# Second layer's beginning moved into the last feed-forward batch, and the final function, product, sum and store done group by group

## The chip, the core and the metric

The kernel runs on one core of a Trainium2 chip. Its engines are TensorE (PE, with its weight loads PEld), VectorE (DVE), ScalarE (ACT), GpSimd (POOL) and SyncE (SP, which issues most DMAs). Each engine works through its own queue in order, and engines wait for each other on semaphores. The metric is the device time of one execution in microseconds (us); lower is better.

## What is computed

Two blocks are computed on an input `x` of 8 x 512 x 128, float32. Each adds to `x` a product of a first function and the Silu of a second:

```python
x = L0_attn_x
xn = _layernorm(x, axis=-1)
s = _L0_attn_ref(xn, ...)            # a selective scan, 16 states
g = _silu(_L0_ffn_ref(xn, ...))      # two layers: local attention (window 64), then a gated feed-forward
x = x + s * g
xn = _layernorm(x, axis=-1)
s = _L1_attn_ref(xn, ...)            # token mixing by two small networks
g = _silu(_L1_ffn_ref(xn, ...))      # attention over positions, then 8 experts, the best 2 gated in
x = x + s * g
```

The two layers of `_L0_ffn_ref` are the same function with other weights, one after the other. Each shifts half of the channels by one token, projects to queries, keys and values, normalises and rotates queries and keys, attends locally, and then runs layer norm, an up-projection, Gelu and a down-projection. The last line of the program, `x + s * g` of the second block, is the part that the change calls final function (the Silu), product and sum.

## The kernel before

**First block.** Layer l of the gating network and half l of the scan states run together, in one rolling pattern over 8 batches (`turn`, lines 772, 1055, 1436 and 2042). A batch has four tiles of 128 tokens; a step of the pattern is one tile of attention and two scan states. Within the steps TensorE projects keys and queries (`project`, L1905) and values (`values`, L1910), transposes them (`turn_qk`, L1919), forms scores (L2064), weighs values (L1943) and multiplies by the scan weights (L1968, L2070); VectorE scans, takes maxima (L1442) and rotates queries; ScalarE squares (L980), exponentiates and copies PSUM banks to SBUF (L986, L991); GpSimd takes powers (L685) and rotates keys (L695 to L699). After the eight batches a second loop over batches runs the feed-forward part (`ffn`, lines 1115, 1512 and 2118): up-products (L2124, L2125), Gelu (L1119), the gate product on VectorE (L1522), down-products (L2132) and the sum into `state` (L1527).

**Between the layers** all engines meet (`meet`, line 322: each engine drains, counts itself, and waits for all others). Then SyncE moves the first batch of `state` into `hpad`, shifted, and loads the feed-forward weights of layer 1 (L574 to L576). TensorE waits for all nine weight loads, projects keys and queries of the first tile, transposes the scan weights (`turn_wbc`, L1975) and multiplies the norm's offset by the up-weights (`b1_products`, L1981). VectorE scales the rotary tables (L1351), sums squares (L1300), norms the key (L1307), rotates the query and scales the up-weights (L1355). GpSimd zeroes (L708 to L712), takes powers and rotates the key. Then they meet again, and the pattern starts with `values` (L1910).

**Second block.** After the token mixing come the experts, in eight groups g = 2m + h of four tiles of 128 tokens each (m is the block of positions, h the half of the batches). Per expert e TensorE forms two up-products (L2302) two experts ahead and a down-product of expert e - 2 (L2311); ScalarE applies Gelu (L1236) and VectorE adds the result, weighted, to `e_acc` (L1798). Among these stand the pieces that prepare the next group: GpSimd stages its attention output (`stage`: a copy, L849, and a sum, L853), TensorE transposes it at expert 2 (`turn_att`, L2216), projects it (L2222), transposes its norm (L2228) and routes it (L2234). The order on each engine is written out by hand. On GpSimd it is, per group:

```python
if ahead:
    stage(g + 1, m if h == 0 else m + 1, 1 - h)
if pos:
    products_qk(m + 1, h)
if ahead:
    e_rstd_of(g + 1)
if pos:
    products_pv(m + 1, h, range(h * HALF, (h + 1) * HALF))
store(g, m, h)
```

`store` (L864) waits for the last expert of g and copies `e_acc` into the key's place in `qkv`. After all eight groups the engines meet once more; then ScalarE applies Silu to four blocks (L1261), VectorE multiplies (L1863) and adds (L1865) each, and SyncE stores each (L632).

Of the kernel before, what the change touches and what calls it, by code (L numbers as in the profile page):

```python
# [22 lines left out]
ALU = mybir.AluOpType  # L23
# [3 lines left out]
P = 128  # L27
# [48 lines left out]
def build(nc, I, out):  # L76
    with ExitStack() as ctx:
# [75 lines left out]
        layer_end = cut.at  # L153
        hpad = cut(WIN + SEQ)
        squares = cut(2, HEADS * HD)
# [8 lines left out]
        vals = cut(MT, HEADS * HD)  # L164
        edge = cut(MT, HEADS * HD)
        probs = cut(2, PAIRS, KEYS)
# [25 lines left out]
        cut.at = layer_end  # L192
        f_stats = cut(MT, 6)
        f_mv = cut(MT, 2)
        f_var = cut(MT)
        f_rstd = cut(MT)
        f_h = cut(SEQ)
        f_hn = cut(MT, P)
        f_hnT = cut(SEQ)
# [110 lines left out]
        fin = cut(2, NB, P)  # L310
        fo = cut(2, NB, P)
# [44 lines left out]
        NLW = 9  # L356
# [191 lines left out]

        QUARTERS = 4

# [7 lines left out]
        def _(sp):  # L558
# [14 lines left out]
            def load_ffn(l):  # L573
                sp.dma_start(w1[:, :, 0:HID], I["L0_ffn_w1"][l].rearrange("p (c n) -> p c n", c=2)).then_inc(layer_weights_loaded, 16)  # L574
                sp.dma_start(w2[:, 0:FT - 1], I["L0_ffn_w2"][l, 0:(FT - 1) * P].rearrange("(t p) n -> p t n", p=P)).then_inc(layer_weights_loaded, 16)
                sp.dma_start(w2[0:HID - (FT - 1) * P, FT - 1], I["L0_ffn_w2"][l, (FT - 1) * P:HID]).then_inc(layer_weights_loaded, 16)  # L576
# [9 lines left out]
            load_ffn(0)  # L586
# [4 lines left out]

            def first_shift(l):
                sp.wait_ge(tokens_padded.sem, l + 1)
                shift(0)
# [17 lines left out]
            first_shift(0)  # L612
            copy_edges(0)
            meet(sp, "sp", 1)
            load_attention(1)
            meet(sp, "sp", 2)
# [10 lines left out]
            for nth in range(5, 7):  # L627
                meet(sp, "sp", nth)
            out_v = out.rearrange("b (m p) d -> p m b d", p=P)
            for m in range(MT):  # L630
                sp.wait_ge(z_final_done.sem, z_final_done.at(m, 1))
                sp.dma_start(out_v[:, m], fo[:, m % 2]).then_inc(z_stored[m % 2], 16)  # L632
            for s in z_stored:
                sp.wait_ge(s, 16 * MT // 2)
# [3 lines left out]
        def _(pool):  # L638
# [117 lines left out]
            for l in range(LAYERS):  # L756
                it0 = l * NB
                if l:
                    pad()
                    pad_tokens()  # L760
# [4 lines left out]
                    meet(pool, "pool", 3)  # L765
# [42 lines left out]
                meet(pool, "pool", l * 3 + 2)  # L808
# [104 lines left out]

            def group(m, h, ahead, pos, first=False):
# [14 lines left out]
                store(g, m, h)  # L929
# [8 lines left out]
            meet(pool, "pool", 6)  # L938
# [3 lines left out]
        def _(act):  # L942
# [66 lines left out]
            def copy_wbc(l, k):  # L1009
                act.wait_ge(wbc_turned.sem, wbc_turned.at(l, k + 1))  # L1010
                act.activation(wbc.rearrange("p h s k -> p (h s k)")[:, k * 512:(k + 1) * 512], bank[2 + k % 2][:, :], ACT.Copy).then_inc(wbc_copied.sem, 1)
# [27 lines left out]
            for l in range(LAYERS):  # L1039
                it0 = l * NB  # L1040
                if l:
                    square(it0, 0, 0)
                    square(it0, 0, 1)
                    for k in range(4):
                        copy_wbc(l, k)
                    meet(act, "act", 3)
# [68 lines left out]
                def ffn(b, it, nxt):  # L1115
# [14 lines left out]
                ffn(NB - 1, it_last, False)  # L1130
                meet(act, "act", l * 3 + 2)
# [92 lines left out]
            def group(m, h, ahead, pos, first=False):  # L1224
                g = m * 2 + h
                step = FIRST_STEP if first else STEP
                for e in range(EXP):
# [12 lines left out]
                    if ahead:  # L1240
# [16 lines left out]
            meet(act, "act", 6)  # L1257

            for m in range(MT):
                v = qkv[:, m, :, P:2 * P]  # L1260
                act.activation(v, v, ACT.Silu).then_inc(z_silu_done.sem, 1)  # L1261
# [3 lines left out]
        def _(dve):  # L1265
# [78 lines left out]
            def scale_rotary(l):  # L1344
                dve.wait_ge(layer_weights_loaded, 16 * NLW * (l + 1))
# [1029 lines left out]
```

## Time and profile before

| | us |
|---|---|
| median of 3 runs | 1557.12 (1556.15 to 1558.0) |
| profiled execution, whole | 1556.9 |
| profiled execution, span of instructions | 1555.2 |
| mean granted TensorE clock | 0.973 |

A row of the timeline gives the start, the length, engine, line, operation, output and input, how many instructions, and in brackets how long the engine had been idle and who released it. A row of the chain of waits gives start, length and what the end of the program was waiting for then. Ends of products on TensorE are modelled, so the length of a merged row holds the drain of its last one.

### The profile page before, as it was taken

How to read it: one execution, taken by the hardware profiler on the slowest of the kernel's cores; microseconds unless marked ns; L12 is line 12 of the kernel's file. 1: busy time of each engine (PE TensorE's matmuls, PEld its weight loads, DVE VectorE, ACT ScalarE, POOL GpSimd, SP SyncE). 2: the span in 40 equal slices, each digit the busy share in tenths (PEclk: the TensorE clock that was granted, in tenths of full speed). 3: DMA queues.
4: the chain of work that ended last, by engine and by line, in shares of the span. 5: the costliest groups of instructions: out<-in, count | busy, mean ns of one | idle time of the engine just before them, and what ended most of it. 6: DMA issues, size and time to landing. Idle time of an engine off the chain costs nothing.

```text
span 1555.2 us, 31798 instructions
## 1 busy us (share of the span) xinstructions
PE 1445.2 (93%) x10076; PEld 901.6 (58%) x10076; DVE 1235.0 (79%) x2719; ACT 887.0 (57%) x2111; POOL 967.7 (62%) x1021
## 2 busy tenths in 40 slices
PE   4799999999989599999999989899999998999995
PEld 2366666666644356666666654544555566677764
DVE  5699999999976299999999976556666778888964
ACT  3678778778733278778778753323333443344443
POOL 5699999999921389999999941233324455343510
PEclk9899999999999699999999999799999999999998
DMA  5001101111110111010011032000000000000001
GB/s 148 14 23 28 30 20 30 24 24 24 26 56 0 27 25 32 21 30 22 19 30 30 21 103 69 1 0 1 0 0 0 1 1 0 1 1 0 0 1 54
DMA packets 35677, 36.52 MB, mean 23 GB/s; under 512 B 6208, under 2 KB 25751, under 8 KB 35607
## 3 DMA queue, kind: packets, MB, share of 16 engines
q1 hardware_dynamic: 35524, 35.62, 8.9%
q8 instruction: 37, 0.61, 0.2%
q14 instruction: 34, 0.27, 0.1%
q10 hardware_dynamic: 82, 0.02, 0.0%
HBM read 14.66 MB, written 2.10 MB: 11 GB/s over the span
## 4 chain that ended last, share of the span: by engine, by line
PE 73%; DVE 16%; issue 4%; POOL 3%; ACT 2%; DMA 1%; ACTq 0%; DVEq 0%; POOLq 0%; SPq 0%; PEldq 0%
PE bank L1905 8%; PE bank L1968 7%; PE bank L2070 7%; PE bank L1943 4%; PE bank L2311 4%; PE bank L1919 4%; PE bank L1910 4%; PE bank L2302 4%; PE bank L1927 4%; PE bank L1961 3%; PE bank L2064 3%; PE bank L2124 3%; PE bank L2132 3%; PE bank L2125 3%; PE bank L2174 3%
## 5 line engine op out<-in xcount | busy, mean ns | idle before, releaser
L1069 ACT ACTIVATE scratch<-bank,big,scratch 128x128 f32<-128x128 f32 x512 | 229.8, 462 | 35.8 <-DVE big L1444 35.8
L685 POOL TENSOR_TENSOR scratch<-scratch,pow_half 128x8 f32<-128x8 f32 x128 | 212.1, 1657 | 11.6 <-POOL scratch L681 2.0
L991 ACT ACTIVATE scratch<-bank 128x512 f32<-128x512 f32 x192 | 114.9, 599 | 126.1 <-PE bank L1910 103.8
L770 POOL TENSOR_TENSOR big<-big 128x512 f32 (+1 forms) x128 | 163.9, 1280 | 2.9 <-DVE big L1462 2.5
L1236 ACT ACTIVATE scratch<-bank,scratch 128x512 f32<-128x512 f32 x128 | 82.0, 685 | 135.5 <-PE bank L2311 114.1
L1455 DVE TENSOR_TENSOR_SCAN big<-big,bank 128x512 f32<-128x512 f32 x128 | 155.6, 1216 | 2.3
L1905 PE MATMUL bank<-scratch 128*128 128x512 f32 x256 | 141.1, 635 | 15.3 <-DMA scratch<-in_L_ffn_w 8.7
L2311 PEld LDWEIGHTS bank<-scratch 128*128 128x128 f32 x1024 | 123.9, 194 | 29.6 <-issue 23.2
L1968 PE MATMUL bank<-big,scratch 128*128 (+1 forms) x256 | 132.5, 599 | 0.0
L2070 PE MATMUL bank<-big,scratch 128*128 (+1 forms) x256 | 131.1, 594 | 0.0
L2311 PE MATMUL bank<-scratch 128*128 128x128 f32 x1024 | 125.4, 278 | 5.1 <-DVE rot_raw L1798 3.2
L2302 PE MATMUL bank<-scratch 128*128 128x512 f32 x256 | 119.9, 601 | 3.5 <-ACT scratch L1236 2.2
L1448 DVE SCALAR_TENSOR_TENSOR bank<-bank,scratch,big 128x512 f32<-128x512 f32 x128 | 96.6, 755 | 28.7 <-PE bank L1968 28.7
L1798 DVE SCALAR_TENSOR_TENSOR rot_raw<-bank,scratch,rot_raw 128x128 f32<-128x128 f32 x256 | 71.4, 343 | 45.9 <-PE bank L2311 44.8
L1069 ACT ACTIVATION_READ_ACCUMULATOR scratch<-bank,big,scratch 128x1 f32 x512 | 106.5, 208 | 0.0
L1919 PEld LDWEIGHTS bank<-ident,scratch 128*128 128x128 f32 x512 | 62.6, 143 | 75.8 <-issue 33.9
L1300 DVE TENSOR_REDUCE scratch<-scratch 128x8 f32<-128x512 f32 x128 | 87.2, 681 | 17.3 <-ACT scratch L980 16.0
L1462 DVE SCALAR_TENSOR_TENSOR big<-bank,scratch,big 128x512 f32<-128x512 f32 x128 | 96.1, 751 | 2.4
L1442 DVE TENSOR_REDUCE bank<-bank 128x4 f32<-128x512 f32 x128 | 88.8, 694 | 10.0 <-PE bank L2064 5.3
L814 POOL TENSOR_SCALAR scratch<-scratch 128x4 f32<-128x4 f32 x32 | 6.2, 193 | 139.5 <-DVE scratch L1571 138.9
L1152 ACT ACTIVATE scratch<-bank,scratch 128x512 f32<-128x512 f32 x92 | 63.2, 687 | 49.7 <-PE bank L2174 49.7
L980 ACT ACTIVATE scratch<-bank 128x512 f32<-128x512 f32 x128 | 76.9, 602 | 25.3 <-PE bank L1905 25.3
(252 smaller groups left out, 3436.4 us busy)
## 6 DMA issues: line engine op xcount, KB each, us to landing
scratch<-scratch SPq DMA_DIRECT2D x112, 128.0 KB, 2.3
big<-in_L_attn_x SPq DMA_DIRECT2D x16, 256.0 KB, 4.5
scratch<-in_L_attn_W SPq DMA_DIRECT2D x4, 512.0 KB
scratch<-big SPq DMA_DIRECT2D x16, 128.0 KB, 2.2
out<-scratch SPq DMA_DIRECT2D x4, 512.0 KB, 3.2
scratch<-big SPq DMA_DIRECT2D x16, 127.8 KB, 2.3
scratch<-in_L_ffn_wqkv SPq DMA_DIRECT2D x2, 768.0 KB
scratch<-in_L_attn_h_w SPq DMA_DIRECT2D x4, 256.0 KB
```

The costliest lines, as they stand in the source:

```text
L685: pool.tensor_tensor(rnorm[:, m % 2, h8], sumsq_c[:, h8], pow_half[:, 0:HEADS], ALU.pow).then_inc(rnorm_done.sem, 1)
L770: pool.tensor_tensor(batch(y_all, b), batch(y_all, b), ch[:, s % 2], ALU.add).then_inc(y_added.sem, 1)
L991: ins = act.activation(out_ap, in_ap, ACT.Copy)
L1069: ins = act.activation(probs[:, eo, r], bank[4 + eo][:, r * KEYS:(r + 1) * KEYS], ACT.Exp, scale=rnorm[:, m % 2, HEADS + h:HEADS + h + 1], ...
L1448: dve.scalar_tensor_tensor(out=bank[6][:, :], in0=bank[6][:, :], scalar=abc[:, 1, s:s + 1], in1=batch(u_all, b), op0=ALU.add, op1=ALU.mult ...
L1455: dve.tensor_tensor_scan(hs, abar[:, s % 2], bank[6][:, :], 0.0, ALU.mult, ALU.add).then_inc(scan_done.sem, 1)
L1905: pe.matmul(bank[w][:, :], hpad[:, WIN + t * P:WIN + (t + 1) * P], wqkv[:, w], start=True, stop=True).then_inc(proj_filled.sem, 1)
L1919: ins = pe.transpose(bank[w][:, r * P:(r + 1) * P], t[:, 0, r * P:(r + 1) * P], ident[:])
L1968: pe.matmul(bank[6][:, :], wbc[:, 0, s % NSH], xt0[:, at], start=True, stop=True).then_inc(scan_b_filled.sem, 1)
L2070: pe.matmul(bank[7][:, :], wbc[:, 1, s], batch(xt0, b), start=True, stop=True).then_inc(scan_c_filled.sem, 1)
L2302: pe.matmul(bank[2 + n % 4][:, :], m_up[:, e, f * P:(f + 1) * P], e_zT[:, h], start=True, stop=True).then_inc(e_up_filled.sem, 1)
L2311: ins = pe.matmul(bank[6 + x % 2][:, i * P:(i + 1) * P], e_hid[:, x % 2, f, i * P:(i + 1) * P], m_dn[:, x, f], start=(f == 0), stop=(f == 1))
```

## The change

- The working memory is laid out anew, so that only `squares`, `vals` and `probs` of the attention share space with the feed-forward part; `hpad` is free during the feed-forward part.
- In the last feed-forward batch of layer 0 (`lead`), TensorE projects keys and queries of the first tile of layer 1 ahead of the up-products, and transposes the scan weights ahead of the last down-product, into banks 7, 2, 3 and 4; ScalarE squares ahead of its Gelus; VectorE scales the rotary tables and sums squares at the beginning, norms the key after the second gate product and rotates the query after the third.
- SyncE loads the attention weights and up-weights of layer 1 after the attention of layer 0, and shifts the first batch as soon as its feed-forward sum is done. It alone waits for all engines at the end of the layer (the others count themselves with `leave`), then loads the down-weights and copies edges.
- `b1_products` and the scaling of the up-weights stay behind the layer's end; the wait for their result moves behind the first `values` and `turn_qk`.
- In the experts, ScalarE applies the Silu of group g - 1 between experts 3 and 4 of group g; GpSimd multiplies and adds group g - 1 in place after `store(g)`; SyncE stores eight halves instead of four blocks. The last group isn't stored by GpSimd: VectorE counts each of its four tiles, ScalarE applies Silu to each straight from `e_acc`, and VectorE multiplies and adds. The last meeting point goes.

```diff
@@ SyncE
             copy_edges(0)
             meet(sp, "sp", 1)
             load_attention(1)
+            load_up(1)
+            sp.wait_ge(f_added.sem, f_added.at(0, 1))
+            shift(0)
             meet(sp, "sp", 2)
-            first_shift(1)
-            load_ffn(1)
+            sp.wait_ge(layer_weights_loaded, 16 * (NLW + NLW_EARLY))
+            load_down(1)
+            copy_edges(1)
             meet(sp, "sp", 3)
-            copy_edges(1)
-            meet(sp, "sp", 4)
...
+            for g in range(2 * MT):
+                m, h = g // 2, g % 2
+                sp.wait_ge(z_final_done.sem, z_final_done.at(g, 1))
+                sp.dma_start(out_v[:, m, h * HALF:(h + 1) * HALF], qkv[:, m, h * HALF:(h + 1) * HALF, P:2 * P]).then_inc(z_stored[g % 2], 16)
@@ GpSimd
                 if l:
                     pad()
-                    pad_tokens()
                     rsqrt(it0, 0, 0)
                     rotate_k(it0, 0)
                     sum_q(it0, 0)
                     rsqrt(it0, 0, 1)
-                    meet(pool, "pool", 3)
...
+            def finish_group(g, m, h):
+                wait_alone(pool, z_silu_done.sem, z_silu_done.at(g, 1))
+                z = z_slot(m, h)
+                pool.tensor_tensor(z, z, of_group(s_out, m, h), ALU.mult).then_inc(z_product_done.sem, 1)
+                wait_alone(pool, z_product_done.sem, z_product_done.at(g, 1))
+                pool.tensor_tensor(z, z, of_group(x1, m, h), ALU.add).then_inc(z_final_done.sem, 1)
+
...
-                store(g, m, h)
+                if ahead:
+                    store(g, m, h)
+                if not first:
+                    finish_group(g - 1, m if h else m - 1, 1 - h)
@@ ScalarE
-                def ffn(b, it, nxt):
+                def ffn(b, it, nxt, lead=False):
+                    if lead:
+                        square(it + 1, 0, 0)
+                        square(it + 1, 0, 1)
...
+            def z_silu(g, m, h):
+
+                act.wait_ge(e_stored.sem, e_stored.at(g, 1))
+                z = z_slot(m, h)
+                act.activation(z, z, ACT.Silu).then_inc(z_silu_done.sem, 1)
...
+                    if not first and e == 3:
+                        z_silu(g - 1, m if h else m - 1, 1 - h)
+                if not ahead:
+                    act.activation(pexp[:, 0, 0:1], pow_half[:, 0:1], ACT.Silu)
+                    for i in range(MT):
+                        act.wait_ge(e_y_added.sem, e_y_added.at(g, EXP + i))
+                        act.activation(z_slot(m, h, i, 1), e_acc[:, h, i:i + 1], ACT.Silu).then_inc(z_silu_done.sem, 1)
@@ VectorE
                     copy_columns(l)
-                    scale_rotary(l)
-                    sum_squares(it0, 0, 0)
-                    sum_squares(it0, 0, 1)
-                    norm_k(it0, 0)
-                    dve.wait_ge(rot_scaled.sem, rot_scaled.at(l, 6))
-                    rotate_q(it0, 0)
                     scale_w1(l)
-                    meet(dve, "dve", 3)
...
-                def ffn(b, it, nxt, later):
+                def ffn(b, it, nxt, later, lead=False):
+                    if lead:
+                        scale_rotary(l + 1)
+                        sum_squares(it + 1, 0, 0)
+                        sum_squares(it + 1, 0, 1)
...
+                        if j == 1 and lead:
+                            norm_k(it + 1, 0)
+                            dve.wait_ge(rot_scaled.sem, rot_scaled.at(l + 1, 6))
+                    if lead:
+                        rotate_q(it + 1, 0)
...
+            n, g = MT - 1, 2 * MT - 1
+            dve.wait_ge(z_final_done.sem, z_final_done.at(g - 1, 1))
+            for i in range(HALF):
+                z = z_slot(n, 1, i, 1)
+                dve.wait_ge(z_silu_done.sem, z_silu_done.at(g, i + 1))
+                dve.tensor_tensor(z, z, of_group(s_out, n, 1, i, 1), ALU.mult).then_inc(z_product_done.sem, 1)
+            for i in range(HALF):
+                z = z_slot(n, 1, i, 1)
+                dve.wait_ge(z_product_done.sem, z_product_done.at(g, i + 1))
+                ins = dve.tensor_tensor(z, z, of_group(x1, n, 1, i, 1), ALU.add)
+            ins.then_inc(z_final_done.sem, 1)
@@ TensorE
-                if l:
-                    pe.wait_ge(layer_weights_loaded, 16 * NLW * (l + 1))
-                    project(it0, 0, 1)
-                    project(it0, 0, 0)
-                    for k in range(4):
-                        turn_wbc(l, k)
-                    b1_products(l)
-                    meet(pe, "pe", 3)
                 pe.wait_ge(wbc_copied.sem, wbc_copied.at(l, 4))
-                pe.wait_ge(b1_added.sem, b1_added.at(l, 1))
                 ring0 = [0]
                 values(it0, ring0, 0)
                 turn_qk(it0, 0, 1)
+                if l:
+                    pe.wait_ge(f_added.sem, f_added.at(it0 - 1, 1))
+                    b1_products(l)
+                pe.wait_ge(b1_added.sem, b1_added.at(l, 1))
...
+                    if lead:
+                        pe.wait_ge(layer_weights_loaded, 16 * (NLW * (l + 1) + NLW_EARLY))
+                        project(it + 1, 0, 1)
+                        project(it + 1, 0, 0)
                     for j in range(FT):
...
+                        if j == FT - 1 and lead:
+                            for k in range(4):
+                                turn_wbc(l + 1, k)
                         ins = pe.matmul(bank[6][:, :], w2[:, j], f_act[:, j], start=(j == 0), stop=(j == FT - 1))
```

## Rows read from the trace of the kernel before

**Rows 1.** The page, busy time of each engine, share of the span, instructions.

```profile
PE 1445.2 (93%) x10076; PEld 901.6 (58%) x10076; DVE 1235.0 (79%) x2719; ACT 887.0 (57%) x2111; POOL 967.7 (62%) x1021
```

**Rows 2.** The chain of waits, 485 to 560 us: start, length, what is waited for.

```profile
496.55 0.44 PE bank L2032 x4
...
506.46 0.86 PE bank L2125 x2
...
510.87 2.70 PE bank L2132 x6
...
528.70 1.09 POOL scratch L695
...
532.59 1.26 POOL scratch L705
...
540.04 2.04 PE bank L1905 x2
...
547.45 0.71 DVE bank L1442
```

**Rows 3.** Windows: busy PE, PEld, DVE, ACT, POOL, then granted clock, DMA share, GB/s.

```profile
513.60:522.30 8.70, 0.03 (x1) 0.03 (x1) 1.01 (x3) 0.00 (x0) 2.19 (x3) 0.68 0.34 90
```

**Rows 4.** The chain of waits, 1500 to 1556 us.

```profile
1536.87 0.53 DVE rot_raw L1798 x2
...
1538.41 1.28 ACT L1261
...
1543.30 3.22 DMA out<-scratch
...
1550.28 1.23 DVE scratch L1865
```

**Rows 5.** The timeline, 505 to 562 us, VectorE and one TensorE row.

```profile
508.07 0.75 DVE L1522 SCALAR_TENSOR_TENSOR scratch<-bank,scratch 128x512 f32<-128x512 f32 x1 [1.78 <-ACT scratch L1119]
...
511.62 0.75 DVE L1522 SCALAR_TENSOR_TENSOR scratch<-bank,scratch 128x512 f32<-128x512 f32 x1 [1.08 <-ACT scratch L1119]
...
522.33 1.57 DVE L1351 TENSOR_TENSOR scratch<-rot_raw,scratch 128x256 f32<-128x256 f32 x6 [7.34 <-DMA scratch<-in_L_ffn_w]
...
528.60 1.40 PE L1981 MATMUL bank<-scratch 128*128 128x1 f32 x12
```

**Rows 6.** The timeline, one expert of the last group.

```profile
1516.69 1.95 PE L2311 MATMUL bank<-scratch 128*128 128x128 f32 x16
...
1518.47 1.88 PE L2302 MATMUL bank<-scratch 128*128 128x512 f32 x4
...
1518.73 1.27 ACT L1236 ACTIVATE scratch<-bank,scratch 128x512 f32<-128x512 f32 x2 [2.24 <-PE bank L2311]
```

**Rows 7.** The timeline of GpSimd between the third and fourth group.

```profile
1380.04 0.82 POOL L864 COPY big<-rot_raw 128x512 f32 x1 [4.93 <-DVE rot_raw L1798]
1380.80 0.61 POOL L849 COPY scratch<-big 128x512 f32 x1
```

**Rows 8.** The view of line 853: length in ns, least, median, most; starts.

```profile
L853 POOL TENSOR_TENSOR scratch<-big,scratch x8: 1274/1439/1448, 1237.6 to 1483.0; 128x512 f32<-128x512 f32 x8
```

**Rows 9.** The timeline of TensorE at four group boundaries.

```profile
1352.75 0.65 PE L2216 MATMUL bank<-ident,scratch 128*128 128x128 f32 x4 [1.23 <-POOL scratch L849]
...
1383.64 0.60 PE L2216 MATMUL bank<-ident,scratch 128*128 128x128 f32 x4
...
1390.05 1.90 PEld L2311 LDWEIGHTS bank<-scratch 128*128 128x128 f32 x16 [0.52 <-DVE rot_raw L1798]
...
1418.03 0.65 PE L2216 MATMUL bank<-ident,scratch 128*128 128x128 f32 x4 [1.96 <-POOL scratch L849]
...
1483.06 0.66 PE L2216 MATMUL bank<-ident,scratch 128*128 128x128 f32 x4 [1.72 <-POOL scratch L849]
```

**Rows 10.** The timeline of TensorE in the second group.

```profile
1323.08 3.75 PE L2311 MATMUL bank<-scratch 128*128 128x128 f32 x16 [3.25 <-DVE rot_raw L1798]
1326.63 3.10 PE L2302 MATMUL bank<-scratch 128*128 128x512 f32 x4
```

More of the change, by code:

```diff
@@ L153, in build @@
         layer_end = cut.at
+        f_stats = cut(MT, 6)
+        f_mv = cut(MT, 2)
+        f_var = cut(MT)
+        f_rstd = cut(MT)
+        squares_at = cut.at
+        squares = cut(2, HEADS * HD)
+        vals_at = cut.at
+        vals = cut(MT, HEADS * HD)
+        probs = cut(2, PAIRS, KEYS)
         hpad = cut(WIN + SEQ)
-        squares = cut(2, HEADS * HD)
         sumsq = cut(2, 2 * HEADS)
@@ L807, in _ @@
                     f_rstd_of(pool.snap(l * NB + b))
-                meet(pool, "pool", l * 3 + 2)
+                if l + 1 < LAYERS:
+                    leave(pool, "pool")
+                else:
+                    meet(pool, "pool", 4)
             def rstd(b, k, ag, vr, rs):
@@ L1129, in _ @@
                 it_last = l * NB + NB - 1
-                ffn(NB - 1, it_last, False)
-                meet(act, "act", l * 3 + 2)
+                ffn(NB - 1, it_last, False, l + 1 < LAYERS)
+                if l + 1 < LAYERS:
+                    leave(act, "act")
+                else:
+                    meet(act, "act", 4)
             def gate_silu(i):
@@ L1256, in _ @@
             group(MT - 1, 1, False, False)
[L1257 to L1261, printed above, removed]
         @block.vector
@@ L1534, in _ @@
                 ffn(NB - 2, it_last - 1, True, False)
-                ffn(NB - 1, it_last, False, False)
-                meet(dve, "dve", l * 3 + 2)
+                ffn(NB - 1, it_last, False, False, l + 1 < LAYERS)
+                if l + 1 < LAYERS:
+                    leave(dve, "dve")
+                else:
+                    meet(dve, "dve", 4)
             dve.tensor_copy(n1b_wide, cols[:, R_N1B:R_N1B + 1].to_broadcast([P, P]))
@@ L1799, in group @@
                                                        op0=ALU.mult, op1=ALU.add)
-                    ins.then_inc(e_y_added.sem, 1)
+                        if not ahead and e == EXP - 1:
+                            ins.then_inc(e_y_added.sem, 1)
+                    if ahead or e < EXP - 1:
+                        ins.then_inc(e_y_added.sem, 1)
                     if first:
@@ L1854, in _ @@
             group(MT - 1, 1, False, False)
-            meet(dve, "dve", 6)
-            for m in range(MT):
-                dve.wait_ge(z_silu_done.sem, m + 1)
-                if m >= 2:
-                    dve.wait_ge(z_stored[m % 2], 16 * (m // 2))
-                so = s_out.rearrange("p (s m c) -> p m s c", s=NB, m=MT)[:, m]
-                xo = x1.rearrange("p (s m c) -> p m s c", s=NB, m=MT)[:, m]
-                dve.tensor_tensor(fin[:, m % 2], so, qkv[:, m, :, P:2 * P], ALU.mult).then_inc(z_product_done.sem, 1)
-                dve.wait_ge(z_product_done.sem, z_product_done.at(m, 1))
-                dve.tensor_tensor(fo[:, m % 2], fin[:, m % 2], xo, ALU.add).then_inc(z_final_done.sem, 1)
+            n, g = MT - 1, 2 * MT - 1
[9 more added lines that the diff above has]
+            ins.then_inc(z_final_done.sem, 1)
         @block.tensor
@@ L1970, in turn_wbc @@
             def turn_wbc(l, k):
-                if k >= 2:
+                if k >= 2 and not l:
                     pe.wait_ge(wbc_copied.sem, wbc_copied.at(l, k - 1))
@@ L2137, in _ @@
                 it_last = l * NB + NB - 1
-                ffn(NB - 1, it_last, False)
-                meet(pe, "pe", l * 3 + 2)
+                ffn(NB - 1, it_last, False, l + 1 < LAYERS)
+                if l + 1 < LAYERS:
+                    leave(pe, "pe")
+                else:
+                    meet(pe, "pe", 4)
             pe.wait_ge(second_weights_loaded, 16 * len(second_list))
```

56 lines of the change are left out of this document (25 added, 31 removed).

## The prediction

> **What bounds the kernel now.** I read the page's busy shares first: TensorE is busy for 93% of the span [rows 1], so a change pays only where TensorE stands still. The chain of waits shows two such places, and the change touches both. The first is the seam between the two layers of the gating network: the last product of layer 0 ends at 513.57 us (510.87 and 2.70), the chain then runs through other engines, a weight load and two meeting points, and the rolling pattern starts only with the projection at 540.04 and the first maxima at 547.45 [rows 2]. The granted clock was 0.68 in the idle stretch [rows 3], and the restart ran at the lower level, 1.2 GHz: a pair of passes took 2.04 at 540.04 where it took 0.86 at 506.46 [rows 2]. The second is the tail: the last weighted sum of the experts ends at 1537.40, and gate function, product, sum and four stores of 512 KB follow it to 1555.2 [rows 4].
>
> The profiled execution took 1556.9 us for a span of 1555.2, so 1.7 us lie around it. The median of the three runs, 1557.12, is 0.2 above this execution. The sum is made on the span, and 1.9 is added at the end.
>
> **The seam.** Into the last feed-forward batch of layer 0 go two projections, two squares, the rotary scaling, two sums of squares, key norm, query rotation, and 16 transposes of scan weights (their copies follow the batch); two meeting points go. On TensorE a projection is a pair of passes, 0.86 [rows 2], so two put 1.7 ahead of the batch's products. Transposes come at 0.44 for four [rows 2], 1.8 for 16. They stand ahead of the batch's last product, which then ends at 513.57 + 1.7 + 1.8 = 517.1.
>
> VectorE's moved work lies beside this. The rotary scaling, 1.57 for six [rows 5], and two reductions, 0.7 each like the one of the maxima [rows 2], make 3.0 ahead of the batch's first product; that waited 1.78 and now comes 1.7 later [rows 5], so 3.5 is there. The key norm (another 0.7) fits the 1.08 ahead of the batch's third product [rows 5], the query rotation lies beside the transposes. Cover gone, each costs its own length, 0.7 at the likeliest. GpSimd's key rotation needs 3.9 from its first operation to the next in its queue [rows 2]; begun near 513.0 it ends near 517.0, and TensorE wants it near 518.0, after the value product. The moved shift, up-weight load and zeroing on GpSimd have the feed-forward beside them. SyncE's down-weight load now stands ahead of the edge copies in its queue, two issues, while the first reader of an edge comes several us later: nothing.
>
> From 517.1 on: VectorE's add, 0.75 like its other passes of 512 columns [rows 5], 0.65 by estimate for drain and column copies, then the weight scaling beside the bias products of 1.40 [rows 5], and 0.3 for the bias add and hand-over. That is 520.3 for the projection that started at 540.04: 19.7 less. TensorE stands still for fractions of a us at a time, so it should stay at the upper level, and the passes up to the first scores, some 4 us, no longer take half as much again: 2.1 less, of which I estimate that GpSimd's power operation for the next key norm gives 0.4 back. I take 21.4 for the seam; bounds 19.7 (nothing from the clock) and 22. In layer 0 the first products move ahead of the bias wait too; nothing, since their copies wait for ScalarE's function work.
>
> **The tail.** The last meeting point, a table load of 1.28 in the open and the four rounds over full blocks go [rows 4]. Seven of eight groups are finished earlier. Of the eighth stay the last piece's Silu (128 columns, no row; below the 0.63 of 512 columns in a Gelu pair of 1.27 [rows 6]; I take 0.4), a product and four sums, each an eighth of the columns that cost 1.23 [rows 4] but with a fixed part, 0.3, and a store of 256 KB. Twice the size took 3.22 [rows 4]; between half of that and all of it I take 2.7, since part is fixed. Today 0.5 follow the last landing. So 1537.4 + 0.4 + 0.3 + 1.2 + 2.7 + 0.5 = 1542.5: 12.7 less (11.5 to 13.8).
>
> **What the groups pay.** In group g GpSimd's queue holds: stage of g+1, query-key products, variance root, value products, store(g), and now finish(g-1), a product and a sum over 128x512. Behind it stands the next stage, which TensorE waits for. Today the stage's copy follows store at once [rows 7]. The nearest row for the new operations is the stage's own sum, 1.27 to 1.45, mostly 1.44 [rows 8]; two of them and two semaphore steps make 2.7 to 3.1, I take 2.9. The Silu that finish waits for was done four experts earlier, so that wait is met.
>
> TensorE's transposes of the staged tile wait for GpSimd's copy today at three of the five boundaries that get a finish ahead of a stage: 1.23, 1.96 and 1.72 [rows 9]. There all 2.9 arrive, 8.7 in all, and the waits become 4.1, 4.9 and 4.6. At the other two (1383.64 [rows 9], and one like it at 1448.91) the copy ends at 1381.4 [rows 7], 2.1 ahead of need: 0.8 is late, and a wait of 0.52 for VectorE's first weighted sum [rows 9] goes in turn: 0.35 each, 0.7 together. Five boundaries cost 9.4 (7 to 11).
>
> A wait of that length does more. After one of 3.25, 16 products took 3.75 instead of 1.95 and the next four 3.10 instead of 1.88 [rows 6, 10]: the lower level, 3.0 lost. After the waits of 1.23 to 1.96 the rates stayed full. So each of the three long waits costs between 0 and 3.0 more; being longer than the one that lost it, they get 2.5 each, 7.5 together.
>
> The Trainium skill, page "TensorE: Matmul & The Clock Gate", section "HAM oscillation — how this bites in real kernels", says that recurring waits between bursts of products set the clock back each time. The one such row among the experts agrees; by it the three cost 9.0 and the time is 1541.5.
>
> ScalarE gets a Silu between experts 3 and 4 of seven groups: table load 1.28 [rows 4], Silu 0.63, and 1.28 to load Gelu's table again. Per expert it is busy for 1.27, then waits 2.24 [rows 6]. Load and Silu, 1.91, fit. The second load comes after the wait; its Gelu pair is ready 2.55 after that, and TensorE wants the banks one expert, 3.5, later. Nothing, with 0.9 of cover; without cover up to 3.2 per group. The seven early stores have a free queue.
>
> **Sum.** 1555.2 - 21.4 - 12.7 + 9.4 + 7.5 = 1538.0 of span, 1540 for the median.
>
> **Rivals.** (1) The long waits leave the clock up: 7.5 less, 1532.5. For it: no row among the experts shows a wait of 4 to 5. Against: the shorter one of 3.25. (2) Finish costs nothing, as GpSimd's idle 4.93 ahead of store [rows 7] could hold it: 1540 - 16.9 = 1523. Against: the queue puts finish behind store, on the wrong side of that idle time. (3) Slower: ScalarE's Silu isn't covered. Price 1.28 + 0.63 + 1.28 = 3.19 in seven groups, 22.3; with 16.9 that exceeds the gains of 34.1 by 5, 1562. It decides from (34.1 - 16.9) / 7 = 2.5 per group. Against: the waits of 2.24. Partly uncovered it gives 1545 to 1553. (4) The seam keeps a wait, such as for the key rotation on GpSimd: 1543 to 1550.
>
> (5) The finish holds up the gates of the next group on VectorE as well. As a mechanism of this kernel that is one more wait of up to 3.25, like the one in [rows 10], at two boundaries: 1546.5. For it: the stage's sum widens from 1.27 to 1.44 beside VectorE [rows 8]. Against: the finish only pushes longer products back.
>
> The Trainium skill, page "SBUF — State Buffer", section "SBUF: two separate sides", has the rule behind (5): a VectorE operation with two SBUF inputs and a GpSimd operation shut each other out for the whole instruction.
>
> **Chances and range.** Forecast, with two or three falls of the clock: 50%, 1536 to 1544. (1) 20%. (2) 12%. Partly uncovered ScalarE or (4): 10%, 1543 to 1553. (5) 4%. (3) 4%. From 1523 to 1548 the range takes in the forecast, (1), (5), half of (2) and half of the 10%: about 85%. What a measurement of this kernel can tell from no change is about 0.2%, 3 us: faster 95%, same 1%, slower 4%.
>
> **What the profile after would show.** Seam: no weight-load wait between the layers, no TensorE idle piece over 2 us, projections at 0.86 a pair, the first maxima of layer 1 near 526. Tail: under 6 us from the last expert product to the end. Groups: TensorE's wait for the stage copy at 4 to 5 at the second, fourth and sixth boundary, two new GpSimd rows of 1.3 to 1.45 between store and stage copy, and half rate behind. ScalarE: table loads for Silu with no wait of TensorE behind them. I am wrong if those waits stay under 2 us, if a new TensorE wait stands behind expert 4, or if the seam still holds a wait of several us.

## The result and the profile after

The changed kernel takes 1533.9 us (median; 1533.15 to 1535.43) where the kernel before took 1556.63 beside it (1555.02 to 1558.0): a ratio of 0.9861, interval 0.9848 to 0.9873. The forecast was 1540 with a range of 1523 to 1548. The profiled execution has a span of 1531.4 against 1555.2, 23.8 less. The start times of the same instructions in both traces split this difference without a remainder. The columns "before" and "after" give the time at which a stretch ends, the difference is that of its length:

| stretch, ended by | before | after | difference | forecast |
|---|---|---|---|---|
| opening: first maxima of layer 0 | 69.49 | 68.38 | -1.1 | 0 |
| layer 0 and the seam: first maxima of layer 1 | 547.45 | 524.71 | -21.6 | -21.4 |
| layer 1, token mixing, first group: GpSimd's first store | 1308.93 | 1284.59 | -1.6 | 0 |
| groups: end of the last weighted sum | 1537.40 | 1527.04 | +14.0 | +16.9 |
| tail: end of the span | 1555.2 | 1531.4 | -13.4 | -12.7 |

The page shows that TensorE has the same work and that its share of the span rose by one point only [rows 1]:

```profile
PE 1444.0 (94%) x10076; PEld 901.3 (59%) x10076; DVE 1225.1 (80%) x2719; ACT 907.0 (59%) x2133; POOL 984.8 (64%) x1033
```

**The seam**, in the timeline from the last down-product on (start, length, engine, line, operation, tiles, count, idle time before it and its releaser), then one row of the windows (busy times, then granted clock):

```profile
514.20 1.28 POOL L716 TENSOR_TENSOR scratch<-scratch 128x512 f32<-128x512 f32 x1
514.91 1.02 PE L2180 MATMUL bank<-scratch 128*128 128x512 f32 x2
...
516.20 1.10 PE L1956 MATMUL bank<-scratch 128*128 128x512 f32 x2 [0.26 <-issue]
...
517.13 0.60 PE L1965 MATMUL bank<-ident,scratch 128*128 128x128 f32 x4
...
519.22 1.12 PE L1951 MATMUL bank<-scratch 128*128 128x512 f32 x2 [0.25 <-DVE scratch L1395]
...
524.71 0.70 DVE L1473 TENSOR_REDUCE bank<-bank 128x4 f32<-128x512 f32 x1
```

```profile
515.90:524.50 8.60, 8.08 (x67) 4.99 (x66) 5.02 (x9) 5.21 (x8) 4.65 (x5) 1.00 0.21 53
```

In the kernel before, TensorE stood still for 8.71 and 6.36 us there:

```profile
522.27 3.78 PE L1905 MATMUL bank<-scratch 128*128 128x512 f32 x4 [8.71 <-DMA scratch<-in_L_ffn_w]
...
536.36 2.05 PE L1910 MATMUL bank<-scratch 128*128 128x512 f32 x2 [6.36 <-POOLq L324]
```

These idle stretches, which [rows 2] and [rows 3] go through, are now two gaps of a quarter of a us. The granted clock is 1.00 where it was 0.68. The key rotation (L716) ends at 515.48, ahead of the transposes that need it (517.13).

**The groups.** TensorE's transposes of the staged tile at the five boundaries (the first, third and fifth are called odd below), with the wait in brackets, and the products behind the first and the last of the long waits:

```profile
1330.91 0.65 PE L2268 MATMUL bank<-ident,scratch 128*128 128x128 f32 x4 [3.62 <-POOL scratch L867]
1331.40 2.79 PE L2354 MATMUL bank<-scratch 128*128 128x512 f32 x4
...
1364.45 0.66 PE L2268 MATMUL bank<-ident,scratch 128*128 128x128 f32 x4 [0.83 <-POOL scratch L867]
...
1400.47 1.11 PE L2268 MATMUL bank<-ident,scratch 128*128 128x128 f32 x4 [4.95 <-POOL scratch L867]
...
1434.04 0.66 PE L2268 MATMUL bank<-ident,scratch 128*128 128x128 f32 x4 [0.84 <-POOL scratch L867]
...
1469.97 1.12 PE L2268 MATMUL bank<-ident,scratch 128*128 128x128 f32 x4 [4.88 <-POOL scratch L867]
1470.88 3.62 PE L2354 MATMUL bank<-scratch 128*128 128x512 f32 x4
```

These are [rows 9] after the change: 1.23, 1.96 and 1.72 became 3.62, 4.95 and 4.88. Behind them the four products take 2.79 to 3.62 instead of 1.88 [rows 6]; in the windows the granted clock is 0.58 for the 6.8 us behind the third:

```profile
1469.90:1476.70 6.80, 6.73 (x24) 4.67 (x25) 2.54 (x7) 0.60 (x1) 1.44 (x2) 0.58 0.15 41
```

GpSimd's timeline at the third long boundary shows why: product and sum (L935, L937) stand between store (L882) and stage copy (L867), 2.94 from 1466.17 to 1469.11. In [rows 7] the copy follows the store at once.

```profile
1465.39 0.82 POOL L882 COPY big<-rot_raw 128x512 f32 x1 [5.50 <-DVE rot_raw L1841]
1466.17 1.26 POOL L935 TENSOR_TENSOR big<-big  x1
1467.70 1.47 POOL L937 TENSOR_TENSOR big<-big  x1 [0.27 <-POOL big L935]
1469.11 0.80 POOL L867 COPY scratch<-big 128x512 f32<-128x512 f32 x1
```

**The tail**, in the timeline: Silu of four pieces runs beside the last weighted sums, and the store is issued 1.6 us after the last of these.

```profile
1525.91 1.12 DVE L1841 SCALAR_TENSOR_TENSOR rot_raw<-bank,scratch,rot_raw 128x128 f32<-128x128 f32 x4 [0.66 <-PE bank L2363]
1526.30 1.08 ACT L1291 ACTIVATE big<-rot_raw 128x128 f32<-128x128 f32 x4 [1.12 <-DVE rot_raw L1841]
1526.96 0.88 DVE L1906 TENSOR_TENSOR big<-big 128x128 f32<-128x128 f32 x4
1527.76 0.89 DVE L1910 TENSOR_TENSOR big<-big 128x128 f32<-128x128 f32 x4
1528.67 0.38 SPq L649 DMA_DIRECT2D out<-big  x1
```

### The profile page after: what moved, and what is told of

It is laid out like the page before. It is cut to its first block, busy times and chain, and to the rows that moved or that the text cites. A ratio compares the mean times of both kernels' runs of the same rounds, so it can differ in the third digit from the quotient of the medians.

```text
span 1531.4 us, 31825 instructions
## 1 busy us (share of the span) xinstructions
PE 1444.0 (94%) x10076; PEld 901.3 (59%) x10076; DVE 1225.1 (80%) x2719; ACT 907.0 (59%) x2133; POOL 984.8 (64%) x1033
## 4 chain that ended last, share of the span: by engine, by line
PE 76%; DVE 14%; issue 4%; POOL 3%; ACT 1%; ACTq 0%; DMA 0%; DVEq 0%; POOLq 0%; PEldq 0%
PE bank L1951 8%; PE bank L2014 7%; PE bank L2111 7%; PE bank L2363 5%; PE bank L2354 5%; PE bank L1989 4%; PE bank L1965 4%; PE bank L1973 4%; PE bank L2007 4%; PE bank L1956 3%; PE bank L2105 3%; PE bank L2169 3%; PE bank L2180 3%; PE bank L2170 3%; PE bank L2226 3%
## 5 line engine op out<-in xcount | busy, mean ns | idle before, releaser
L1018 ACT ACTIVATE scratch<-bank 128x512 f32<-128x512 f32 x192 | 114.9, 599 | 118.5 <-PE bank L1956 96.4
L1951 PE MATMUL bank<-scratch 128*128 128x512 f32 x256 | 138.4, 624 | 6.9 <-ACT scratch L1013 6.6
L2354 PE MATMUL bank<-scratch 128*128 128x512 f32 x256 | 124.0, 618 | 3.5 <-ACT scratch L1272 2.2
L2226 PE MATMUL bank<-scratch 128*128 128x512 f32 x184 | 87.1, 605 | 0.0
```

The costliest lines, as they stand in the source:

```text
L1018: ins = act.activation(out_ap, in_ap, ACT.Copy)
L1951: pe.matmul(bank[w][:, :], hpad[:, WIN + t * P:WIN + (t + 1) * P], wqkv[:, w], start=True, stop=True).then_inc(proj_filled.sem, 1)
L2226: pe.matmul(bank[4 + n % 2][:, :], w_up[:, k, j * P:(j + 1) * P], src, start=True, stop=True).then_inc(mlp_up_filled.sem, 1)
L2354: pe.matmul(bank[2 + n % 4][:, :], m_up[:, e, f * P:(f + 1) * P], e_zT[:, h], start=True, stop=True).then_inc(e_up_filled.sem, 1)
```

## The experiments

The theory after the result: the seam gains 21.6 and the tail 13.4 independently of each other; the groups lose 14.0, of which 7.9 are waits for a stage copy that GpSimd's finish pushes back (less two shorter waits that went), and 6.1 are the lower clock behind three of these waits. The rivals: the loss is ScalarE's (Silu and table loads), or the products are slow for another reason than the idle time ahead of them. Three stretches of each trace serve as measures, taken from the same instructions as in the table above: the groups, from the first store to the end of the last weighted sum; of these the five boundaries that get a finish, from the second store to the seventh; and the tail behind the groups. The boundaries are the better measure, since the groups also hold the piece from the first store to the second, in which no finish stands: it takes 41.7 to 41.9 in the kernel before, the changed one, the finish ahead and the four throwaway products, and 40.2 to 40.3 in the other six, for a reason told at the end. The ratio is to the kernel before, run again beside each.

| kernel | median | ratio to before | groups | boundaries | tail |
|---|---|---|---|---|---|
| before | 1556.63 | 1 | 228.5 | 159.8 | 17.8 |
| changed | 1533.9 | 0.9861 (0.9848 to 0.9873) | 242.4 | 173.7 | 4.4 |
| finish ahead of the store | 1522.51 | 0.9778 (0.9762 to 0.9795) | 230.4 | 161.7 | 4.5 |
| seam alone | 1533.9 | 0.9858 (0.9841 to 0.9874) | 226.4 | 159.3 | 17.8 |
| finish alone | 1556.13 | 1.0 (0.999 to 1.0009) | 240.4 | 173.3 | 4.5 |
| eight throwaway products in a wait | 1535.81 | 0.9869 (0.9852 to 0.9885) | 241.2 | 174.1 | 4.4 |
| four throwaway products | 1529.22 | 0.9815 (0.9795 to 0.9834) | 236.0 | 167.5 | 4.4 |
| finish with its sum cut | 1529.3 | 0.9827 (0.9811 to 0.9843) | 236.5 | 169.4 | 4.4 |
| no Silu in the early groups | 1534.7 | 0.986 (0.9844 to 0.9877) | 240.8 | 173.7 | 4.4 |
| first steps of layer 1 behind | 1542.01 | 0.9901 (0.9884 to 0.9917) | 240.8 | 173.7 | 4.5 |

**Finish ahead of the store.**

```diff
-                if ahead:
-                    store(g, m, h)
                 if not first:
                     finish_group(g - 1, m if h else m - 1, 1 - h)
+                if ahead:
+                    store(g, m, h)
```

> The changed kernel with one thing turned round: GpSimd multiplies and adds group g - 1 ahead of the store of group g, not behind it. GpSimd stood idle for 4.93 to 5.50 us ahead of that store. Theory (the product and the sum cost what they cost because they stand between the store and the next stage copy, and the clock falls behind the longer waits): the three long waits of TensorE go back to 1.2 to 2.0 us, the lower rates behind them go, and the 14.0 us that the groups lost come back: 1520, between 1518 and 1523. Rival A (the Silu on ScalarE with its two table loads holds the groups up): unchanged, 1533 to 1535. Rival B (the clock falls for another reason than the length of the waits): only the 7.9 us of waits come back, 1526.

Measured: 1522.51, inside the theory's bounds and 11.4 below the changed kernel. GpSimd's timeline at the boundary that had the wait of 4.95, then TensorE's at the three odd boundaries:

```profile
1388.38 1.27 POOL L935 TENSOR_TENSOR big<-big  x1
1389.93 1.27 POOL L937 TENSOR_TENSOR big<-big  x1 [0.27 <-POOL big L935]
1393.99 0.81 POOL L882 COPY big<-rot_raw 128x512 f32 x1 [2.80 <-DVE rot_raw L1841]
1394.84 0.61 POOL L867 COPY scratch<-big 128x512 f32 x1
```

```profile
1330.31 0.66 PE L2268 MATMUL bank<-ident,scratch 128*128 128x128 f32 x4 [0.81 <-POOL scratch L867]
...
1395.58 0.88 PE L2268 MATMUL bank<-ident,scratch 128*128 128x128 f32 x4 [1.94 <-POOL scratch L867]
1396.26 3.38 PE L2354 MATMUL bank<-scratch 128*128 128x512 f32 x4
...
1462.36 0.66 PE L2268 MATMUL bank<-ident,scratch 128*128 128x128 f32 x4 [1.75 <-POOL scratch L867]
```

The two operations now lie in time in which GpSimd waited anyway, and 2.80 of that wait are left. The stage copy follows the store at once and the waits are near those of [rows 9]. The boundaries take 161.7, 12.0 less; they are not quite back at 159.8, since the clock fell once more behind the wait of 1.94 (3.38 for four products). This is the fastest version found.

**The two halves alone.** The seam's half keeps the old ending (a last meeting point, four full blocks); the finish's half keeps the old seam.

```diff
-                if not first:
-                    finish_group(g - 1, m if h else m - 1, 1 - h)
...
+            meet(act, "act", 5)
+            for m in range(MT):
+                v = qkv[:, m, :, P:2 * P]
+                act.activation(v, v, ACT.Silu).then_inc(z_silu_done.sem, 1)
```

> Only the first half of the change: layer 1's beginning stays in the last feed-forward batch, while the final function, product, sum and store are done after a last meeting point of all engines, in four full blocks, as in the kernel before. Theory (the groups lose 14.0 us to the finish and the tail gains 13.4): the two halves of the change are independent, and the second half is worth 0.6 us in all, so this takes 1533, between 1531.5 and 1535, with the groups' waits as before (1.2 to 2.0) and the old tail of 17.8 us. Rival (the seam's gain is in part due to the new tail or the reverse): more than 2 us away from that.

Measured: 1533.9 (1532.56 to 1536.04), the changed kernel's time; that the digits agree is chance.

> Only the second half of the change: the seam between the layers as before, and the final function, product, sum and store group by group. Theory (the groups lose 14.0 to 16 us to the finish behind the store, the tail gains 13.4): 1557, between 1555 and 1560, so no gain from this half. Rival (the finish costs nothing by itself and the losses belong to the changed layout or the other half): 1543.

Measured: 1556.13, a ratio of 1.0 (0.999 to 1.0009). So the second half of the change is worth nothing as it stands: its boundaries are 13.5 longer than before, its tail 13.4 shorter. All of the change's gain is the seam's. (Without a finish behind a store the boundaries take 159.8 in the kernel before and 159.3 in the seam alone, so their own spread is about 0.5.)

**The clock behind the waits.** Throwaway products into the bank that the transposes overwrite, `turn_att(g + 1, 8 if h == 0 and not first else 0)`, so at the three long boundaries:

```diff
-            def turn_att(g):
-                pe.wait_ge(e_att_staged.sem, e_att_staged.at(g, 1))
+            def turn_att(g, fill=0):
                 pe.wait_ge(e_zT_copied.sem, e_zT_copied.at(g - 1, 1))
+                for i in range(fill):
+                    pe.matmul(bank[0][:, :], m_up[:, 0, 0:P], e_zT[:, 0], start=True, stop=True)
+                pe.wait_ge(e_att_staged.sem, e_att_staged.at(g, 1))
```

> The changed kernel, with eight throwaway products of 128x512 ahead of the transposes of the staged tile at the three boundaries with a long wait (their bank is overwritten right after). They take 3.4 us at the upper level, inside waits of 3.62, 4.95 and 4.88, so the waits themselves stay. Theory (the lower rates behind these waits come from TensorE having stood idle): the rates stay at the upper level and the 6.1 us lost behind the three waits come back: 1528, between 1526.5 and 1530. Rival (the products are slow there for another reason, such as GpSimd or SyncE working beside them): unchanged, 1533 to 1535.

Measured: 1535.81, by the number the rival's case. The trace shows that the throwaway work was mis-sized: eight products are sixteen passes and outlast the wait.

```profile
1398.46 7.03 PE L2267 MATMUL bank<-scratch 128*128 128x512 f32 x16
```

Behind it the rate is full (1.88 for four products at 1405.77). Three times 6.87 in place of waits of 13.45 in all is 7.2 more, less 6.1 of clock is 1.1 more; the boundaries show 0.4 more. The rest of the 1.9 by which the median is higher lies elsewhere, so this run does not bear the theory out by its time. With half of the products:

> The changed kernel with four throwaway products of 128x512 ahead of the transposes of the staged tile at the three boundaries with a long wait. Each product runs as two passes of 0.43 us in this type, so with eight of them the throwaway work itself took 6.87 us and outlasted the waits of 3.6 to 5.0; four take 3.44 and stay inside. Theory (the lower rates behind the long waits come from TensorE having stood idle): the transposes and products behind the waits run at full rate, and about 6 us come back: 1528, between 1526.5 and 1530. Rival (the slow products there have another cause): rates as in the changed kernel, 1533 to 1535.

Measured: 1529.22, with a wide spread (1525.42 to 1531.42; the trace is of the slowest run); the boundaries are 6.2 shorter than in the changed kernel, against 6.1 expected. Products and what is left of the wait make 5.0 at the middle boundary, as in the changed kernel, and the rates behind it are full, as the timeline and then the granted clock of a window behind it (1.00) show:

```profile
1398.11 3.60 PE L2267 MATMUL bank<-scratch 128*128 128x512 f32 x8
1403.15 0.66 PE L2270 MATMUL bank<-ident,scratch 128*128 128x128 f32 x4 [1.45 <-POOL scratch L867]
1403.65 1.88 PE L2356 MATMUL bank<-scratch 128*128 128x512 f32 x4
```

```profile
1403.10:1407.20 4.10, 4.04 (x25) 3.09 (x26) 2.71 (x8) 0.60 (x1) 4.10 (x5) 1.00 0.23 64
```

GpSimd, VectorE and SyncE do the same beside them as in the changed kernel, so the slow products are slow because TensorE had stood idle.

**Half of the finish.**

```diff
-                pool.tensor_tensor(z, z, of_group(x1, m, h), ALU.add).then_inc(z_final_done.sem, 1)
+                pool.tensor_tensor(z[:, :, 0:1], z[:, :, 0:1], of_group(x1, m, h)[:, :, 0:1], ALU.add).then_inc(z_final_done.sem, 1)
```

> The changed kernel, with the sum of the finish cut to one column of 128 for seven of the eight groups, which leaves most of the final addition out; so about half of the work stands between the store and the next stage. Each GpSimd delay falls by about 1.2 us. Theory: the three long waits become 2.4, 3.7 and 3.6, 3.6 us less in all; the short waits at the other two boundaries go, but the waits of 1.22 for VectorE that they had swallowed come back in part, 0.4 each. With the clock falling behind each of the three as now: 1531. If a wait of 2.4 no longer makes the clock fall: 1529. If none of the three does: 1525. Rival (the length of GpSimd's work doesn't matter): unchanged, 1533 to 1535.

Measured: 1529.3. The waits became 3.01, 4.17 and 3.62, more than the 2.4, 3.7 and 3.6 expected at the first two, and the clock fell behind each:

```profile
1331.09 0.65 PE L2268 MATMUL bank<-ident,scratch 128*128 128x128 f32 x4 [3.01 <-POOL scratch L867]
1331.58 3.31 PE L2354 MATMUL bank<-scratch 128*128 128x512 f32 x4
```

The short operation still pays its hand-overs: at the first boundary L937 took 0.21, but the copy came 0.36 behind it, and from the product's start to the copy it was 2.0 where it had been 2.6. The short waits at the two even boundaries went, and the waits of 1.2 for VectorE did not come back, against the expectation. The boundaries are 4.3 shorter, so the loss goes with the length of GpSimd's work, about half of this at the even boundaries. Since the lower level followed all three long waits, the run does not tell whether it would follow a shorter one.

**ScalarE.**

```diff
-                z = z_slot(m, h)
-                act.activation(z, z, ACT.Silu).then_inc(z_silu_done.sem, 1)
+                z = z_slot(m, h)[:, :, 0:1]
+                act.activation(z, z, ACT.Copy).then_inc(z_silu_done.sem, 1)
```

> The changed kernel with the Silu of the seven early groups replaced by a copy of one column of 128 in the same place, which leaves that function out of seven eighths of the result, and with it its work and table loads on ScalarE. Theory (ScalarE's idle time covers the Silu and any table load that it brings): unchanged, 1533 to 1535, and TensorE's waits at the boundaries the same within 0.2. Rival (part of the groups' loss is ScalarE's): faster by up to 1.28 + 0.63 + 1.28 = 3.19 us for each of seven groups, and visibly so from 1 us in all, 1511 to 1532.

Measured: 1534.7, with TensorE's waits of the changed kernel (3.62, 0.83, 4.95, 0.82, 4.88) and its boundaries (173.7). Silu and its two table loads cost nothing. The changed kernel's ScalarE in one group shows the cover: the Gelu pair behind the second load starts at once, and the one after it waits 2.11 for TensorE again.

```profile
1369.94 1.28 ACT L1216 ACT_TABLE_LOAD   x1
1371.23 0.63 ACT L1216 ACTIVATE big<-big  x1
1371.88 1.28 ACT L1272 ACT_TABLE_LOAD   x1
1373.18 1.26 ACT L1272 ACTIVATE scratch<-bank,scratch 128x512 f32<-128x512 f32 x2
1376.56 1.27 ACT L1272 ACTIVATE scratch<-bank,scratch 128x512 f32<-128x512 f32 x2 [2.11 <-PE bank L2363]
```

**The seam in two parts.** All `lead` pieces go behind the last down-product, in the same order on each engine (what TensorE gains there is shown; the same lines go from their places among the products):

```diff
                     ins.then_inc(f_down_filled.sem, 1)
+                    if lead:
+                        pe.wait_ge(layer_weights_loaded, 16 * (NLW * (l + 1) + NLW_EARLY))
+                        project(it + 1, 0, 1)
+                        project(it + 1, 0, 0)
+                        for k in range(4):
+                            turn_wbc(l + 1, k)
```

> The changed kernel with the first steps of layer 1 put behind the last down-products instead of among them (projections and scan transposes on TensorE, squares on ScalarE, rotary scaling, sums of squares, key norm and query rotation on VectorE); the early loads and the absence of the meeting points stay. It parts the seam's 21.6 us into what the meeting points and loads held and what the overlap adds. The chain would be: last down-product at 512.3 (515.94 less 1.88 of transposes and 1.81 of projections), projections to 514.1, square and sum 1.3, key power 2.0, key norm 0.7, key rotation and query sum 5.1: first transposes of the key near 523 where they now stand at 517.1. Theory (both parts count, the meeting points and loads for more): slower than the changed kernel by 5 to 8, the upper part if the clock falls in the idle time: 1539 to 1542. Rival A (the meeting points and loads are nearly all): 1534 to 1536. Rival B (the overlap is most of it): over 1545.

Measured: 1542.01, at the upper end of what the theory gave. From the first maxima of layer 0 to those of layer 1 it takes 465.0, where the changed kernel takes 456.3 and the kernel before 478.0. So 13.0 of the 21.6 come from the meeting points and late loads, and 8.7 from the overlap, which here includes the lower clock behind the longer wait. TensorE waits for the key rotation, and runs at the lower level behind it (2.07 for a pair that takes 1.12 above):

```profile
524.42 1.11 PE L1963 MATMUL bank<-ident,scratch 128*128 128x128 f32 x4 [4.01 <-POOL scratch L716]
...
528.14 2.07 PE L1949 MATMUL bank<-scratch 128*128 128x512 f32 x2 [0.26 <-DVE scratch L1395]
```

## Why the prediction was right, and where its sizes were off

The main mechanisms came as forecast; the sizes add up to a span of 1531.4 where 1538.0 was put. Of the 6.6 less, 2.9 are the groups', 0.7 the tail's, 0.2 the seam's, and 2.7 lie in stretches that the prediction put at no change. The measured 1533.9 is below the 1536 to 1544 of the forecast proper, in the part of the range that stood there for rival (1).

**The seam: right, term by term.** Counted on the scale of the kernel before (1.1 more than the trace after shows, for the opening), the last down-product ends at 517.04 (517.1 forecast), the key rotation at 516.6 (near 517.0), the projection starts at 520.3 (520.3), the first maxima come at 525.8 (near 526). The clock stayed up, as forecast. (The addends written down make 520.2, not 520.3.)

**The tail: right.** 4.4 are left of the forecast 5.1. The last Silu is hidden: it ends 0.35 behind the last weighted sum, while VectorE already multiplies the earlier pieces; and from the issue of the store to the end of the span pass 2.7, where 3.2 were put.

**The groups: the mechanism was right, the sum 2.9 too high.** The start times of the store give the five boundaries as +4.1, -0.4, +4.7, -0.4 and +5.9.
- The odd boundaries' waits were forecast at 4.1, 4.9 and 4.6, and are 3.62, 4.95 and 4.88: 8.5 more than before, against 8.7. The GpSimd pair takes 2.9 as put, 2.6 at the first, where the sum runs at 1.26 like the product.
- The even boundaries are the step that failed: 0.7 more was forecast, 0.8 less came. The wait of 0.83 for the copy is there, near the 0.8 put (though the rows leave the copy 2.2 ahead of need, not 2.1). But waits of 1.22 and 1.21 for VectorE's normed tile, at 1396.86 and 1462.13 in the kernel before, are gone in both groups. The prediction read the weight load's wait of 0.52 [rows 9] as the one that would give way; it did not look a group's length ahead on TensorE's own queue. Being 0.83 late would have left 0.4 of each wait. The rest goes because VectorE is sooner: see rival (5).

```profile
1396.86 0.66 PE L2228 MATMUL bank<-ident,scratch 128*128 128x128 f32 x4 [1.22 <-DVE scratch L1691]
```

- The three falls of the clock were put at 2.5 each and took 1.7, 1.7 and 2.7. This is the length from the transposes to the next group of products, 5.66, 5.67 and 6.73, against 4.00 at full rate.

**Rival (1)** gave a time of 1532.5, near what was measured, but its mechanism, a clock that stays up, is not what happened: the clock fell at all three. **Rival (2)**, 1523, is what the order of two calls decides: its place was GpSimd's idle time ahead of the store, and with the finish there the kernel took 1522.51. **Rival (3)** falls with the run without Silu; the forecast had the second table load behind ScalarE's wait, but in four of the seven groups it follows the Silu at once. **Rival (4)**: no wait in the seam reached 0.3 up to the first scores.

**Rival (5)** shows in single operations, but the sum goes the other way. Beside GpSimd's product at 1396.59, VectorE's gate operations (L1757, two inputs from SBUF) last 1.40 where the same line takes 0.43 in the last group:

```profile
1396.73 1.40 DVE L1757 TENSOR_TENSOR scratch<-scratch 128x256 f32<-128x256 f32 x1
...
1496.62 0.43 DVE L1757 TENSOR_TENSOR scratch<-scratch 128x256 f32<-128x256 f32 x1
```

The Trainium skill, page "SBUF — State Buffer", section "SBUF: two separate sides", has the rule that such a pair shuts each other out for a whole instruction; the 1.40 agrees with it, ending 0.28 behind GpSimd's 1.26. But in the kernel before the same gates stand beside the stage's copy and sum and the long products behind them. Here are two of them at an even boundary, before and then after:

```profile
1381.60 1.49 DVE L1715 TENSOR_TENSOR scratch<-scratch 128x256 f32<-128x256 f32 x1
...
1384.82 1.92 DVE L1719 TENSOR_TENSOR scratch<-scratch 128x256 f32<-128x256 f32 x1
```

```profile
1362.11 0.41 DVE L1758 TENSOR_TENSOR scratch<-scratch 128x256 f32<-128x256 f32 x1
...
1363.96 0.72 DVE L1762 TENSOR_TENSOR scratch<-scratch 128x256 f32<-128x256 f32 x1
```

From the first of these operations to the last (L1714 to L1723 before, L1757 to L1766 after) it takes 7.8 us at the even boundaries of the three kernels without a finish behind the store (before, finish ahead, seam alone), which all have the waits of 1.2, and 5.1 with it (5.5 with its sum cut), where none has them. In the changed kernel the operation that makes the normed tile then starts 15.07 us after the store, not 15.66, and TensorE, itself later, finds it done. At the odd boundaries the gates are up to 2.2 longer, but there TensorE stands for the stage copy longer.

**What no step foresaw**: 1.1 in the opening and 1.6 between layer 1 and the first store. Neither can be given to the change. In kernels whose work is the same up to there, the first maxima of layer 0 come between 67.95 and 70.74, and the stretch from the first maxima of layer 1 to the first store takes 759.8 to 762.6. The first of these is, in the widest pair, mostly TensorE's clock: in the opening the changed kernel and the one with the finish ahead, whose programs do not differ there, run the same pair of passes in 1.02 and in 1.92, and start the projections 2.5 apart, at 60.03 and 62.55 (timeline, changed kernel first):

```profile
47.34 1.02 PE L1937 MATMUL bank<-big,scratch 128*128 128x512 f32 x2
```

```profile
48.73 1.92 PE L1937 MATMUL bank<-big,scratch 128*128 128x512 f32 x2
```

Where the second spread comes from was not settled.

## What to carry to other kernels

Work that is taken off the tail and put into a loop costs what it pushes back on its own queue: before placing it, look at what stands behind it in that queue and on which side of the engine's idle time it will land. Here the order of two calls decided between nothing and 11 us. And a wait of TensorE has two prices, its length and the lower clock behind it; the second came to three quarters of the first here.

## What the runs showed of the hardware

Every one of 15 waits of 3.0 to 5.0 us for the stage copy (three each in the changed kernel, the finish alone, the cut finish, the one without Silu and the one with the first steps behind) was followed by TensorE's lower level, at a cost of 1.5 to 2.7 us, and the cost did not go with the length of the wait: 3.62 was followed by 5.50 to 6.52 for the work that takes 4.00, and 4.95 by 5.67 to 6.73. Of the nine waits of 0.77 to 1.96 at the odd boundaries of the kernel before, the finish ahead and the seam alone, one, of 1.94, did the same. The Trainium skill, page "TensorE: Matmul & The Clock Gate", section "HAM oscillation — how this bites in real kernels", has waits between bursts of products set the clock back each time: the 15 long waits agree; eight of the nine short ones, which its example does not have, were followed by no fall.

The length of a wait alone did not tell. At the start of the second group TensorE waits 2.18 to 2.20 us for a Gelu pair in all ten traces. The four products behind took 1.98 in six of them and 3.57 to 3.63 in four, as here in the changed kernel and in the one with the cut finish, whose programs are the same up to there:

```profile
1285.17 1.98 PE L2354 MATMUL bank<-scratch 128*128 128x512 f32 x4 [2.19 <-ACT scratch L1272]
```

```profile
1287.59 3.62 PE L2354 MATMUL bank<-scratch 128*128 128x512 f32 x4 [2.20 <-ACT scratch L1272]
```

The two lengths of the piece from the first store to the second go with this. In those four traces the next wait, for VectorE, is 1.6 instead of 3.25 and the clock stays up behind it; in the other six it falls there, for twenty products in the four with 41.7 to 41.9, for no more than sixteen in the two with 40.3. What decides where it falls was not settled.
